# Batch 0's last layer by seven block products in place of eight, as one more turn of the chunk loop

## What was changed

Batch 0's output was four final tiles of two block products (eight, 24 passes). Now it is a 49th turn of the chunk loop (chunk number LAST) up to where the GELU would come, by seven block products with the folded matrix in the place of the gate and up weights: ScalarE copies the folded matrix of batch 0 to `matrix` in turn 40 and lays it into a free weight slot in turn 44, GpSimd and the splits then treat it as chunk 48. The four sums of batch 0's x1 blocks and seven splits into high and low stand in turns 34 to 46, where four splits stood. The bias products move from turn 47 to turn 48. In turn 48 three outputs leave by ScalarE with the bias added, and one by a VectorE instruction that adds bias and product in place of the usual recombination. Batch 1's tiles keep their form. What only passes arguments and semaphores is left out below.

```diff
--- before.py
+++ after.py
-BIAS_AT = ALL - 1
-X1_SPLIT_AT = (34, 36, 42, 43)
+
+
+LAST = ALL
+BIAS_AT = LAST
+MATRIX_AT = LAST - 4
+X1_SUMS_AT = (42, 42, 34, 44)
+X1_SPLITS = ((36, 2), (43, 0), (43, None), (44, None), (45, 1), (45, None), (46, 3))
...
+
+        LAST_R4 = X01
...
-
-        early_banks = bank_y[0], bank_x, bank_z, bank_y[0]
         final_banks = bank_y[1], bank_x, bank_z, bank_y[0]
+        matrix = g[:, 0, :]
...
-            for n in range(KT * HALVES):
-                sp.wait_ge(final_out, n + 1)
-                sp.dma_start(outT[0, n % KT, :, half(1 - n // KT)], y[:, n, :]
-                             ).then_inc(stored, 16)
+            for n, (done, count) in enumerate(((final_out, 1), (c22_done, fast(LAST)), (final_out, 2), (final_out, 3))):
+                rows, t = (1, 0, 1, 0)[n], (0, 1, 1, 0)[n]
+                sp.wait_ge(done, count)
+                sp.dma_start(outT[0, rows, :, half(t)], y[:, n, :]).then_inc(stored, 16)
...
             def gate_up_sums(c):
                 s = c % WS
-                pool.wait_ge(gu_in[s], 16 * (c // WS + 1))
+                if c < LAST:
+                    pool.wait_ge(gu_in[s], 16 * (c // WS + 1))
+                else:
+                    pool.wait_ge(matrix_placed, 1)
                 if c >= PLAIN + 2:
                     pool.wait_ge(hl_done[1], c - PLAIN - 1)
                 step(pool.tensor_tensor(gu_raw[:, s, E1:E3 + 1, :], gu_raw[:, s, U1:G0 + 1, :],
@@ -352,7 +364,7 @@
             step(pool.memset(eye[:], 0.0))
             step(pool.affine_select(out=eye[:], in_=eye[:], compare_op=ALU.not_equal, fill=1.0, base=0,
...
             def split_sum(b, n):
-                act.wait_ge(sum_done, 4 * b + n + 1)
-                split_x(b, (R5, R6, R7, R4)[n], x_sums[:, n, :])
+                if b < BATCHES:
+                    act.wait_ge(sum_done, 4 * b + n + 1)
+                    split_x(b, (R5, R6, R7, R4)[n], x_sums[:, n, :])
+                else:
+                    act.wait_ge(x1_sum_done[n], 1)
+                    split_x(0, (R5, R6, R7, LAST_R4)[n], x_sums[:, n, :])
...
+                if c - 1 == FOLD_AT[0]:
+                    act.wait_ge(matrix_done, 1)
+                if c - 1 == FOLD_AT[1]:
+                    act.wait_ge(operand_low, 9)
                 for b in range(BATCHES):
                     if c - 1 == LORA_AT[b]:
                         act.wait_ge(product_done, b + 1)
                     if c - 1 == SECOND_THIRD_AT[b]:
                         act.wait_ge(operand_low, 7 + b)
-                    if c - 1 == FOLD_AT[b]:
-                        act.wait_ge(operand_low, 9 + b)
                 act.copy(bank_y[c % 2][:], bank_x[:]).then_inc(seed_done, 1)
...
-                        operand(square(xb_high[0], R3_, b), free_bank(c)[:].rearrange("p (k n) -> p k n", k=KT))
+                if c == FOLD_AT[0]:
+                    act.wait_ge(aux_mm, 5)
+                    act.wait_ge(mix_done, BATCHES * TERMS)
+                    act.copy(matrix, free_bank(c)[:]).then_inc(matrix_done, 1)
+                if c == FOLD_AT[1]:
+                    act.wait_ge(aux_mm, 6)
+                    operand(square(xb_high[0], R3_, 1), free_bank(c)[:].rearrange("p (k n) -> p k n", k=KT))
+                if c == MATRIX_AT:
+                    act.wait_ge(matrix_done, 1)
+                    act.wait_ge(gul_done, MATRIX_AT + 2)
+                    act.copy(gu_raw[:, LAST % WS, 0:2 * KT, :].rearrange("p (m k) n -> p k m n", k=KT),
+                             matrix.rearrange("p (k m n) -> p k m n", k=KT, m=KT)).then_inc(matrix_placed, 1)
                 if c == SECOND_SPLIT_AT:
                     act.wait_ge(eye_added, BATCHES)
                     operand(xb_high[0][:, A2:A2 + BATCHES, :], mixed[:, 0])
                 if c == THIRD_SPLIT_AT:
                     act.wait_ge(eye_added, 2 * BATCHES)
                     operand(xb_high[0][:, R3_:R3_ + BATCHES, :], mixed[:, 1])
-                for n in range(KT * HALVES):
-                    if c == X1_SPLIT_AT[n]:
-                        x1_high(0, *X1_ORDER[n])
-
-            def final_result(n, place):
-                act.wait_ge(aux_mm, 8 + n)
-                act.wait_ge(bias_done, BATCHES)
-                act.activation(y[:, n, :], place[:], ACT.Identity, bias=bias_out[:, 0, n % KT:n % KT + 1]
-                               ).then_inc(final_out, 1)
+                x1_blocks = iter(((R1, 0, 0), (R2, 1, 0), (R3, 1, 1)))
+                for at, n in X1_SPLITS:
+                    block = next(x1_blocks) if n is None else None
+                    if c != at:
+                        continue
+                    if n == 0:
+                        act.wait_ge(aux_mm, 6)
+                    if n is None:
+                        place, row, t = block
+                        act.wait_ge(x1_done, KT * HALVES)
+                        split_x(0, place, xblock(0, row, t))
+                    else:
+                        split_sum(BATCHES, n)
+
+            def evict(out, place, bias):
+                act.activation(out, place, ACT.Identity, bias=bias).then_inc(final_out, 1)
...
+            seed_y(LAST)
             hidden_high(ALL - 1, 1)
             hidden_high(ALL - 1, 0)
-            for n in range(KT * HALVES):
-                if n == 0:
-                    final_result(0, early_banks[0])
-                    final_result(1, early_banks[1])
-                if n == 1:
-                    final_result(2, early_banks[2])
-                if n == KT:
-                    final_result(3, early_banks[3])
-                x1_high(1, *X1_ORDER[n])
+            take_t0(LAST)
+            take_p5(LAST)
+            act.wait_ge(gate_done[0], LAST + 1)
+            act.wait_ge(bias_done, BATCHES)
+            evict(y[:, 0, :], bank_x[:], bias_out[:, 0, 1:2])
+            x1_high(1, 0)
+            x1_high(1, 1)
+            act.wait_ge(gate_done[1], LAST + 1)
+            evict(y[:, 2, :], bank_z[:], bias_out[:, 0, 1:2])
+            x1_high(0, 0)
+            act.wait_ge(up0_done, LAST + 1)
+            evict(y[:, 3, :], bank_y[LAST % 2][:], bias_out[:, 0, 0:1])
+            x1_high(0, 1)
             for n in range(KT * HALVES - 1):
                 act.wait_ge(final_mm, n + 1)
-                act.activation(last_y[n], final_banks[n][:], ACT.Identity, bias=bias_out[:, 1, n % KT:n % KT + 1]
-                               ).then_inc(final_out, 1)
-
+                evict(last_y[n], final_banks[n][:], bias_out[:, 1, n % KT:n % KT + 1])
             n = KT * HALVES - 1
             act.wait_ge(final_mm, n + 1)
-            act.activation(last_y[n][:, :SPLIT], final_banks[n][:, :SPLIT], ACT.Identity,
-                           bias=bias_out[:, 1, KT - 1:KT]).then_inc(final_out, 1)
-            act.wait_ge(final_out, KT * HALVES + n + 1)
+            evict(last_y[n][:, :SPLIT], final_banks[n][:, :SPLIT], bias_out[:, 1, KT - 1:KT])
+            act.wait_ge(final_out, 3 + n + 1)
...
             def split_sum(b, n):
-                split_x(b, (R5, R6, R7, R4)[n], x_sums[:, n, :])
-
-            def x_sum(b, n):
+                if b < BATCHES:
+                    split_x(b, (R5, R6, R7, R4)[n], x_sums[:, n, :])
+                else:
+                    split_x(0, (R5, R6, R7, LAST_R4)[n], x_sums[:, n, :])
+
+            def x_sum(b, n, done=None):
                 if n == 2:
                     ins = dve.scalar_tensor_tensor(x_sums[:, 2, :], xblock(b, 1, 1), -1.0, xblock(b, 0, 1), ALU.mult,
                                                    ALU.subtract)
@@ -579,10 +618,13 @@
                     ins = dve.tensor_tensor(x_sums[:, 0, :], xblock(b, 0, 0), xblock(b, 0, 1), ALU.subtract)
                 else:
                     from_sum = n // 2
-                    dve.wait_ge(sum_done, 4 * b + from_sum + 1)
+                    if done is None:
+                        dve.wait_ge(sum_done, 4 * b + from_sum + 1)
+                    else:
+                        dve.wait_ge(done[from_sum], 1)
                     ins = dve.tensor_tensor(x_sums[:, n, :], xblock(b, 1, 1 - from_sum), x_sums[:, from_sum, :],
                                             ALU.subtract)
-                ins.then_inc(sum_done, 1)
+                ins.then_inc(sum_done if done is None else done[n], 1)
...
+                if c == FOLD_AT[1]:
+                    operand(square(xb_low[0], R3_, 1), free_bank(c)[:].rearrange("p (k n) -> p k n", k=KT),
+                            square(xb_high[0], R3_, 1))
...
-                if c == BIAS_AT:
-                    dve.wait_ge(aux_mm, 7)
-                    for b in range(BATCHES):
-                        dve.tensor_tensor(bias_out[:, b, :], free_bank(c)[:, b * KT:(b + 1) * KT], bias[:, 1, :], ALU.add
-                                          ).then_inc(bias_done, 1)
-                for n in range(KT * HALVES):
-                    if c == X1_SPLIT_AT[n]:
-                        x1_low(0, *X1_ORDER[n])
```

(124 more changed lines are left out.)

## The computation

```python
x = x + mixture_of_experts(x, cond)            # gelu(x G) * (x U) through D: shared MLP + top 2 of 8 experts
x = x + (x @ W_base.T + b_base + lora(x, cond))        # linear in x
x = x + (x @ (sum_g cond_g W2_g * mask2).T + bias2)    # linear in x
x = x + (x @ (sum_g cond_g W3_g * mask3).T + bias3)    # linear in x
```

## Baseline

| | us |
|---|---|
| median of 3 runs | 391.35 (391.1 to 391.73) |
| the profiled execution | 391.07 |
| its span in the profile | 389.0 |
| TensorE (PE) busy | 383.9, 99% of the span |
| VectorE (DVE) busy | 318.8, 82% |
| ScalarE (ACT) busy | 259.0, 67% |
| GpSimd (POOL) busy | 83.2, 21% |
| PE in the chain of work that ended last | 98% |
| granted TensorE clock, every slice | 0.9 or more of full speed |

### One profiled run, no edit

The page is one execution under the profiler, slowest core; times in us unless marked ns, Lnnn a source line. Parts: engine busy times, 40 slices in busy tenths (PEclk is TensorE's granted clock), DMA queues, the critical chain, the costliest instruction groups (busy, mean ns, idle before and its releaser), DMA issues.

```text
span 389.0 us, 5879 instructions
## 1 busy us (share of the span) xinstructions
PE 383.9 (99%) x1721; PEld 317.3 (82%) x1721; DVE 318.8 (82%) x506; ACT 259.0 (67%) x471; POOL 83.2 (21%) x149
## 2 busy tenths in 40 slices
PE   7999999999999999999999999999999999999997
PEld 4888888888888888888888888888888888888886
DVE  4988898899899888888978888998897877877653
ACT  6777567767767766665677667567676666766454
POOL 0447112212311311221221122113111222110000
PEclk9999999999999999999999999999999999999999
DMA  5931212312312232231221113222111121100014
GB/s 193 336 107 55 70 40 77 98 44 68 101 50 67 74 104 67 82 96 42 71 79 42 40 45 101 74 67 74 49 40 43 46 63 48 52 14 27 2 54 162
DMA packets 19855, 28.83 MB, mean 74 GB/s; under 512 B 2672, under 2 KB 9456, under 8 KB 19824
## 3 DMA queue, kind: packets, MB, share of 16 engines
q1 hardware_dynamic: 19248, 27.73, 23.1%
q10 hardware_dynamic: 576, 0.73, 0.6%
HBM read 26.36 MB, written 2.10 MB: 73 GB/s over the span
## 4 chain that ended last, share of the span: by engine, by line
PE 98%; DMA 1%; ACT 0%; SPq 0%; DVE 0%; issue 0%
PE gate L856 12%; PE gate L855 12%; PE gate L854 12%; PE acc L855 11%; PE acc L856 11%; PE acc L854 11%; PE up_even L855 5%; PE up_even L856 5%; PE up_even L854 5%; PE up_odd L856 5%; PE up_odd L855 5%; PE up_odd L854 5%; DMA x<-xT 1%; PE up_even L949 0%; ACT xb_high L370 0%; PE gate L872 0%
## 5 line engine op out<-in xcount | busy, mean ns | idle before, releaser
L401 ACT ACTIVATE gelu<-gate 128x512 f32<-128x512 f32 x96 | 58.1, 606 | 54.3 <-PE gate L856 54.3
L345 POOL TENSOR_TENSOR gu_raw<-gu_raw 128x256 f32<-128x256 f32 x46 | 34.2, 744 | 254.0 <-DVE h_low L619 228.8
L854 PE MATMUL acc<-h_high,dn_high 128*128 128x512 f32 x192 | 74.9, 390 | 0.0
L855 PE MATMUL acc<-h_high,dn_low 128*128 128x512 f32 x192 | 74.8, 390 | 0.0
L856 PE MATMUL acc<-h_low,dn_high 128*128 128x512 f32 x192 | 74.7, 389 | 0.0
L854 PE MATMUL gate<-xb_high,gu_high 128*128 128x512 f32 x190 | 73.9, 389 | 0.0
L856 PE MATMUL gate<-xb_low,gu_high 128*128 128x512 f32 x190 | 73.9, 389 | 0.0
L855 PE MATMUL gate<-xb_high,gu_low 128*128 128x512 f32 x190 | 73.9, 389 | 0.0
L625 DVE TENSOR_TENSOR gate<-gate,t 128x512 f32<-128x512 f32 x46 | 32.2, 700 | 32.4 <-ACT p L433 32.4
L590 DVE TENSOR_TENSOR gu_low<-gu_raw,gu_high 128x896 fp32r<-128x896 f32 (+1 forms) x48 | 52.1, 1088 | 0.2
L386 ACT CAST gu_high<-gu_raw 128x896 fp32r<-128x896 f32 x46 | 44.2, 962 | 0.0
(11 more groups left out here) (161 smaller groups left out, 675.9 us busy)
## 6 DMA issues: line engine op xcount, KB each, us to landing
gu_raw<-w_gate_up SPq DMA_DIRECT2D x48, 256.0 KB, 2.7
dn_raw<-w_down SPq DMA_DIRECT2D x48, 128.0 KB, 2.0
g<-mix SPq DMA_DIRECT2D x16, 256.0 KB, 3.0
x<-xT SPq DMA_DIRECT2D x2, 512.0 KB, 6.4
outT<-y SPq DMA_DIRECT2D x4, 256.0 KB, 2.0
x<-xT ACTq DMA_DIRECT2D x2, 256.0 KB, 4.3
x<-xT SPq DMA_DIRECT2D x2, 256.0 KB, 4.7
m<-masks SPq DMA_DIRECT2D x1, 512.0 KB
```

What stands on the lines that cost most here:

```text
L345: step(pool.tensor_tensor(gu_raw[:, s, E1:E3 + 1, :], gu_raw[:, s, U1:G0 + 1, :], gu_raw[:, s, U0:U0 + 1, :].to_broadcast([P, 2, P]), ALU. ...
L401: act.activation(gelu[:, t, :], (bank_x, bank_z)[t][:], ACT.Gelu_apprx_tanh).then_inc(gelu_done[t], 1)
L854: pe.matmul(out, w_high, v_high, start=start, stop=False, skip_group_check=True)
L855: pe.matmul(out, w_low, v_high, start=False, stop=False, skip_group_check=True)
```

## A guess before measuring

The prediction took TensorE, busy 99% of the span, to bound the kernel: 391.35 us less 0.68 for three passes plus 0.08 of waiting is about 390.75. It predicted 390.7 us, range 390.3 to 391.4.

## Measured

The edit hardly moved the run time (-0.28%).

| | before | after |
|---|---|---|
| median, first comparison | 391.23 us (10 runs) | 390.28 us (10 runs, 389.78 to 390.95) |
| ratio, 95% interval | | 0.9972 (0.9962 to 0.9983) |
| the profiled execution, its span | 391.07, 389.0 | 390.39, 388.6 |
| mean span (before: every run in the experiments; after: these 10 and 8 more) | 389.12 (52 runs) | 388.47 (18 runs) |
| time less span, mean of the same runs (range) | 2.12 (2.07 to 2.17) | 1.79 (1.75 to 1.84) |

The kernel is 0.28% faster (0.17 to 0.38), about 0.95 us in the first comparison, where 0.6 to 0.65 was forecast. The last two rows divide the gain: 0.65 us lie in the span, as much as was forecast in all, and 0.33 us lie outside it, ahead of the first or behind the last instruction that the profile shows.

What follows compares the result with a forecast made beforehand.

Steps and rivals of the forecast that it cites:

- That TensorE bounds the end, and that three passes are worth 0.68 us: TensorE, busy 99% of the span: seven block products for eight take off three passes at 0.227 us, 0.68 us.
- That the added sums and splits on VectorE and ScalarE cost nothing: Turns 42 to 46: added instructions fit in waits of 0.88 us on VectorE and 1.38 on ScalarE; no TensorE stall.
- That batch 1's x1 would just come in time, for 0.05 to 0.1 us of waiting: Kernel's end: TensorE has 12 passes, not 18, before batch 1's first tile; x1 just holds, 0.05 to 0.1 us waiting.
- The half that was called tight: Batch 1's x1 before its first tile: 2.7 us of passes, 0.7 more until the second block; other half about even.
- The terms that the forecast laid there: Tight half of x1: two sums at 0.65, a cast of 0.62, two subtractions of 0.69 fit in some 2.9 us.
- 0.2 as forecast: At the end, VectorE starts x1 after bias and one output, about 0.2 us later than before the change.
- The sum, "391.35 - 0.68 + 0.08 is about 390.75": Whole kernel: 391.35 us before, less 0.68 for three passes, plus 0.08 of waiting, about 390.75 us.
- the case that had got the smaller chance, faster by over 0.2%: Whole kernel's time below 390.57 us, chance 0.28, against 0.63 for within 0.2%.
- The rival that the three passes themselves were worth 0.95 us: Theory C of the experiments: three TensorE passes worth more than their pitch, span 0.95 us below, outside the same; no chance given.

## Afterwards

### Why the prediction was half right, and what it left out

The main cause: the change makes the kernel 0.95 us faster (0.28%, interval 0.17 to 0.38) by two things that come about separately. Three TensorE passes less, on an engine that is idle almost nowhere, give 0.65 us inside the span (the profile's first to last instruction). Another 0.33 us are gained outside the span, where nine instructions more in VectorE's program alone are enough for such a gain (2.12 us outside without them, 1.78 with them).

**That TensorE bounds the end, and that three passes are worth 0.68 us**, was right. The stretch of TensorE's timeline from turn 46's last gate product to batch 1's first tile took 18.62 us before and 17.95 after; with the eighth product put back as three passes whose result is not used it took 18.63, and with three passes left out of the kernel before 17.97. A reader could have had this from the profile before: a pass every 0.227 us, and no wait of TensorE behind the first turns.

**That the added sums and splits on VectorE and ScalarE cost nothing** was right, and less slack was left than their number suggests: ScalarE's idle time ahead of the GELU fell from 1.38 to 0.34 us, VectorE came about 0.25 us late into a turn, and the list of TensorE's waits has none in those turns.

**That batch 1's x1 would just come in time, for 0.05 to 0.1 us of waiting**, was right in size: the passes from the first tile of batch 1 to the end took 5.72 us where they had taken 5.66, because the last block of x1 was ready only at 383.25. It came at the other place of the two. The half that was called tight, the one that TensorE takes first, had time in hand: its blocks were ready at 380.17, and TensorE came to the second of them at 380.62. The terms that the forecast laid there, two sums of 0.65, a cast of 0.62 and two subtractions of 0.69, are 3.3 us end to end and not the 2.9 that were to hold them; they held because the cast ran beside the second sum, and VectorE needed 2.65 us (377.52 to 380.17). x1's first sum started 0.13 us later behind the down product that it needs, and not 0.2 as forecast (0.56 us behind the start of that product's last pass, 0.43 before). By these numbers a change that took another product (0.68 us) off TensorE here would find x1 late; no run tried it.

**The sum, "391.35 - 0.68 + 0.08 is about 390.75" (time before, less three passes, plus a little waiting)**, is the step that failed. It took the difference of the spans for the difference of the times. The time outside the span was 2.12 us before (52 runs) and is 1.79 (18 runs), and this term of -0.33 us was missing. Also 391.35, a median of three, stood 0.18 us above the median of 52 runs (391.17). With both, 391.17 - 0.68 + 0.06 - 0.33 is 390.22; measured were 390.28. Either of the two alone would have left the sum inside the forecast range (390.42 and 390.57); together they put the time just under its 390.3 to 391.4, and made the case that had got the smaller chance, faster by over 0.2%, the true one.

What the 0.33 us hang on was found by adding to the kernel before what the change also adds. Six unused semaphores left 2.10 us outside the span. Nine small instructions on VectorE, seven on ScalarE and three on GpSimd, all without use, brought 1.79 with the span as it was. Three passes left out of the kernel before left 2.12; the same with nine instructions more on VectorE alone brought 1.78 us, and 390.24 us in all: the changed kernel's time. So VectorE's longer program is enough; whether ScalarE's or GpSimd's alone would do it too was not run. Each kernel with 1.8 us shows one packet more on one of the queues that the profile calls instruction queues (18 for 17, of about 8 KB each: 0.14 MB by 17). The Trainium skill, "Runtime: NRT & Kernel Launch", section "Instruction fetch mechanics", says that an engine's program comes in blocks that its sequencer fetches ahead, and that crossing a block's end is mostly hidden. In the span the runs agree: with the three programs longer the mean span was 389.09 us, and 389.12 without. The Trainium skill gives blocks of 16 KiB there; in these traces one queue moves 16 KB a packet (0.23 MB by 14) and the other 8 KB, and what is measured holds here.

Why a packet more within the span goes with a shorter time outside it stays open. The added packet comes at the very end, between 375 and 389 us in the five profiles that have it, while this queue moves nothing after 355 us in the three that have not. That would fit a fetch which in the kernel before falls behind its last instruction, but no run shows what the engines do there.

The rival that the three passes themselves were worth 0.95 us falls by the same stretch of TensorE in four kernels (18.62 and 18.63 us with the passes, 17.95 and 17.97 without). The run times could not have shown it: their intervals are 0.8 us wide or more. The lowest spans do: 388.5 and 388.6 us with the passes, 388.0 and 387.9 without.

### What to carry to other kernels

Where one engine fills the span, as TensorE did here by 99%, the instructions taken off it times its pitch are the gain to expect in the span, and the thing to check is each chain that now has less time behind that engine. Before a difference of a few tenths of a microsecond is put down to a change, take the span off the time of every run of both kernels: what moves outside the span can have a cause of its own, here the length of a program, and was found by padding the old kernel. Compare the same stretch in both traces where the runs scatter more than the effect is large.

### What the runs showed of the hardware

- The time outside the span lay in one of two ranges, 2.07 to 2.17 us or 1.74 to 1.86 us, in all 117 runs whose span is on record (seven kernels), by the kernel and never by the run. Nine 128x1 writes more on VectorE moved its mean from 2.12 to 1.78 us, in a kernel that was otherwise the same.
- The five profiles of kernels with the shorter time have one 8 KB packet more on an instruction queue, in the last 14 us of the span; the three others have none there.
- The scatter between two traces of the changed kernel comes from its first 30 us: the last gate product of turn 46 starts at 361.99 in one and at 361.47 us in the other, and a down product of an early turn at 30.23 and at 29.74. Most of it comes from the weights of an early chunk: the chain of work that ended last in the changed kernel's first profile goes through it (start, us, what).

```profile
16.68 6.34 DMA gu_raw<-w_gate_up
23.09 0.75 POOL gu_raw L357
23.91 0.46 POOL gu_raw L359
24.45 1.42 POOL gu_raw L360
26.00 0.74 issue
26.74 0.60 ACT gelu L417
27.38 0.50 PE gate L913
```

TensorE waited 0.2 us there for the GELU, and the starts of its passes there are 0.56 and 0.34 us apart where 0.23 is usual in this trace; the other trace of the changed kernel has no such wait. In the profile of the kernel before with nineteen small instructions more TensorE waited 0.7 us at the same place, and in that of the kernel before not at all.
